# An RWKV-style block on one core: K's input handed over in halves, and a new order of work in the first two steps

**Profiler page.** The page is one execution under the profiler, slowest core; times in us unless marked ns, Lnnn a source line. Parts: engine busy times, 40 slices in busy tenths (PEclk is TensorE's granted clock), DMA queues, the critical chain, the costliest instruction groups (busy, mean ns, idle before and its releaser), DMA issues.

```text
span 1553.3 us, 50424 instructions
## 1 busy us (share of the span) xinstructions
PE 1506.1 (97%) x22156; PEld 1093.0 (70%) x22156; DVE 895.1 (58%) x1990; ACT 516.0 (33%) x910; POOL 592.3 (38%) x512
## 2 busy tenths in 40 slices
PE   8998999999999999999999999999999999999888
PEld 7876866767777676866767677676776767777564
DVE  3556566465665646666465655645666466554542
ACT  1323423333342233423323332233423323332332
POOL 3344426144262433526144262433525244262331
PEclk9999999999999999999999999999999999999899
DMA  7011102011020201102011010201102011010110
GB/s 294 25 36 41 40 7 74 16 39 53 26 62 6 67 26 36 53 6 75 16 40 52 27 53 14 67 26 36 55 5 75 17 39 52 13 60 8 54 32 27
DMA packets 56442, 68.01 MB, mean 44 GB/s; under 512 B 23264, under 2 KB 40032, under 8 KB 55200
## 3 DMA queue, kind: packets, MB, share of 16 engines
q1 hardware_dynamic: 56224, 64.79, 13.7%
HBM read 43.75 MB, written 8.39 MB: 34 GB/s over the span
## 4 chain that ended last, share of the span: by engine, by line
PE 81%; DVE 12%; POOL 3%; issue 1%; SPq 1%; ACT 1%; DMA 0%; DVEq 0%; ACTq 0%; POOLq 0%
PE pair L1174 30%; PE pair L1182 20%; PE at_ps L1103 4%; PE at_ps L1096 3%; PE pair L1190 3%; DVE x L729 2%; PE att_ps L1165 2%; POOL x L497 2%; PE pair L1263 2%; PE pair L1227 2%; DVE cu L642 2%; PE pair L1265 2%; PE att_ps L1152 1%; PE pair L1206 1%; PE pair L1251 1%
## 5 line engine op out<-in xcount | busy, mean ns | idle before, releaser
L1174 PE MATMUL pair<-x,wts 128*128 128x256 f32 x2016 | 459.4, 382 | 8.2 <-POOL x L497 8.1
L1174 PEld LDWEIGHTS pair<-x,wts 128*128 128x128 f32 x2016 | 374.6, 190 | 63.9 <-ACT zt L945 9.0
L497 POOL TENSOR_TENSOR x<-x,xnT 128x1024 f32<-128x1024 f32 x79 | 171.8, 2175 | 296.2 <-DVE x L729 296.2
L729 DVE SCALAR_TENSOR_TENSOR x<-pair,vecs,sx 128x256 f32<-128x256 f32 x316 | 130.6, 476 | 194.4 <-PE pair L1206 91.5
L926 ACT ACTIVATE at<-at_ps 128x512 f32<-128x512 f32 x128 | 76.0, 594 | 291.8 <-PE at_ps L1103 254.2
L1174 PE MATMUL pair<-yT,wts 128*128 128x256 f32 x512 | 119.0, 386 | 1.5 <-DVE yT L817 1.5
L1182 PE MATMUL pair<-wts,cen 128*128 128x512 f32 x240 | 111.2, 605 | 3.3 <-DVE x L729 2.5
L1103 PE MATMUL at_ps<-rm,kc 128*16 128x128 f32 (+1 forms) x2048 | 111.6, 276 | 2.1 <-issue 2.1
L1182 PE MATMUL pair<-wts,yT 128*128 128x512 f32 x240 | 110.9, 605 | 1.6 <-POOL yT L535 1.6
L1182 PE MATMUL pair<-wts,sx 128*128 128x512 f32 x240 | 109.1, 598 | 0.0
L1174 PEld LDWEIGHTS pair<-yT,wts 128*128 128x128 f32 x512 | 95.9, 192 | 16.8 <-DVE gT L761 3.0
(11 more groups left out here) (207 smaller groups left out, 2485.4 us busy)
## 6 DMA issues: line engine op xcount, KB each, us to landing
rm<-rst SPq DMA_DIRECT2D x1024, 12.0 KB, 1.8
xu<-in_x SPq DMA_DIRECT2D x16, 512.0 KB
wts<-in_wts SPq DMA_DIRECT2D x8, 1024.0 KB, 14.1
kvs<-in_s SPq DMA_DIRECT2D x32, 256.0 KB, 3.2
s<-in_s SPq DMA_DIRECT2D x32, 256.0 KB, 3.2
x<-in_x SPq DMA_DIRECT2D x15, 512.0 KB, 4.2
out<-sx SPq DMA_DIRECT2D x15, 512.0 KB, 2.9
prev<-in_prev SPq DMA_DIRECT2D x32, 4.0 KB, 4.0
```

The costliest lines, as they stand in the source:

```text
L497: gp.tensor_tensor(t, t, xnT[:, :, :, 1:L1].rearrange("p g b t -> p (g b) t"), ALU.add).then_inc(x5_ready, 1)
L729: last = ve.scalar_tensor_tensor(seqs(mixed(name, a), g), ps[:, :, g * L:(g + 1) * L], vecs[:, vec, g:g + 1], seqs(sx, g), ALU.add, ALU.mult)
L1174: last = pe.matmul(ps[:, g // 2, TB * (g % 2):TB * (g % 2 + 1)], wts[:, m, k, g * P:(g + 1) * P], source[:, k, :], start=(k == 0), stop=(k ...
```

**Timings so far.**

| | us |
|---|---|
| median of three runs | 1555.5 (1555.2 to 1555.78) |
| the profiled execution, its own time | 1555.13 |
| span that the profile shows of it | 1553.3 |
| TensorE busy in that span | 1506.1 (97%) |
| VectorE, ScalarE, GpSimd busy | 895.1, 516.0, 592.3 |

**Task.**

```python
xn = _ln(x, ln1_w, ln1_b)
sx = _token_shift(xn, state[:, i1])
xxx = jnp.tanh((xn + sx * maa_x) @ maa_w1).reshape(b, l, 5, 1, EXTRA_MAA)
xxx = jnp.matmul(xxx, maa_w2).reshape(b, l, 5, E)
x5 = xn[:, :, None] + sx[:, :, None] * (maa_stack + xxx)
w = jnp.exp(-jnp.exp(time_decay + jnp.tanh(x5[:, :, 1] @ decay_w1) @ decay_w2))
r, k, v = x5[:, :, 3] @ Wr.T, x5[:, :, 0] @ Wk.T, x5[:, :, 2] @ Wv.T    # then by heads
g = jax.nn.silu(x5[:, :, 4] @ Wg.T)
def step(s, rkvw):
    a = k_t[:, :, :, None] * v_t[:, :, None, :]
    out = jnp.einsum('bhk,bhkd->bhd', r_t, u * a + s)
    return (a + w_t[:, :, :, None] * s, out)
```

**Change tried.** It has three parts. K's input is handed over in halves: VectorE signals after two of the four groups, GpSimd adds in two instructions, and `k.0` goes over input groups in its outer loop, so that its first half reads only groups 0 and 1. In step -1 and step 0 (first block): the loads `S0` and `M1` go ahead of the load `x`, and r·u·k of `chain1` is taken out of it and put ahead of `c1v_0` on VectorE; `kv0` goes ahead of `mixV`. In step 1 (second block): `attb1` and `kv0` go ahead of `mixV` on VectorE, and `c02_1` goes ahead of `A1` on TensorE. Buffers of `c02_1` and `c1v_1` in these steps are changed to fit.

```diff
+BANK_SECOND = {0: BANK | {"c02_1": 1, "c1v_1": 0}, 1: BANK | {"c02_1": 1}}
...
+           1: ["kt0", "V7", "mixWV", "kv0", "A0", "aT1", "V0", "c02_1", "A1", "V1", "c1v_1"] + PE_ORDER[PE_ORDER.index("A2"):],
...
 DVE_EDGE = {-1: ["mixK", "mixW", "mixR", "ln1_stats", "ln1", "mixV", "chain0", "mixG", "chain0b", "chain0c", "xT", "g",
-                 "c02_0", "c1v_0", "chain1"],
-            0: ["mixV", "kv0", "mixW", "c02_1", "c1v_1", "chain1b", "chain1c", "mixK", "mixR", "kv1", "attb0",
+                 "c02_0", "bonv1", "c1v_0", "pairs1"],
+            0: ["kv0", "mixV", "mixW", "c02_1", "c1v_1", "chain1b", "chain1c", "mixK", "mixR", "kv1", "attb0",
...
+            1: ["attb1", "kv0", "mixV", "mixW"] + DVE_ORDER[DVE_ORDER.index("gn_sum"):],
...
+SP_EDGE = {-1: ["x", "F0", "M0", "S0+"],
+           0: ["M1", "x", "F1", "M2", "M3", "out", "x2", "S1", "M4", "M5", "F0", "M6", "M7", "M0"],
...
+                    t = mixed(name, a)[:, :, :].rearrange("p g (b t) -> p (g b) t", b=NB)
+                    old = xnT[:, :, :, 1:L1].rearrange("p g b t -> p (g b) t")
+                    if name == "mixK":
+                        gp.wait_ge(mixk_half, a.count(1, 1))
+                        gp.tensor_tensor(t[:, 0:TB // 64, :], t[:, 0:TB // 64, :], old[:, 0:TB // 64, :], ALU.add)\
+                          .then_inc(x5k_half, 1)
+                        t, old = t[:, TB // 64:, :], old[:, TB // 64:, :]
                     gp.wait_ge(mix_ready, a.count(5, turn_no(name, a) + 1))
...
+            def columns_k(ps, source, whole):
+                for k in range(G):
+                    if k == G // 2:
+                        pe.wait_ge(x5_ready, whole)
+                    for g in range(2):
+                        last = pe.matmul(ps[:, 0, TB * g:TB * (g + 1)], wts[:, WK, k, g * P:(g + 1) * P],
+                                         source[:, k, :], start=(k == 0 and g == 0), stop=(k == G - 1),
+                                         skip_group_check=True)
+                return last
...
+                    if name == "k" and part == 0:
+                        pe.wait_ge(x5k_half, a.count(1, 1))
+                        last = columns_k(ps, mixed(mix, a), whole)
```

More of the change, by code:

```diff
@@ L61 @@
     "xT": 2, "h": 2,
-    "chain1": 1, "chain1b": 0, "chain1c": 0, "chain0": 1, "chain0b": 1, "chain0c": 1, "rch1": 0, "rch1b": 0, "rch0": 1, "rch0b": 1,
+    "bonv1": 1, "pairs1": 1, "chain1": 1, "chain1b": 0, "chain1c": 0, "chain0": 1, "chain0b": 1, "chain0c": 1, "rch1": 0, "rch1b": 0, "rch0": 1, "rch0b": 1,
     "ln1_stats": 2, "ln1": 2, "ln2_stats": -1, "ln2": -1, "att1": -1, "att0": 0,
@@ L112 @@
              LAST + 1: ["ln2_stats@1", "wv"]}
-SP_LAST = {LAST: ["S0", "M1", "F1", "x2@0", "x2@1", "M2", "M3", "M4", "out", "x2", "S1", "M5", "M6", "M7"],
+SP_EDGE = {-1: ["x", "F0", "M0", "S0+"],
+           0: ["M1", "x", "F1", "M2", "M3", "out", "x2", "S1", "M4", "M5", "F0", "M6", "M7", "M0"],
+           LAST: ["S0", "M1", "F1", "x2@0", "x2@1", "M2", "M3", "M4", "out", "x2", "S1", "M5", "M6", "M7"],
            LAST + 1: ["out", "out@0", "out@1"]}
@@ L252, in build @@
         wts_in = [sem(f"wts_in{m}") for m in range(8)]
+        mixk_half, x5k_half = sem("mixk_half"), sem("x5k_half")
         s0_in, kvm_ready, decayed = sem("s0_in"), sem("kvm_ready"), sem("decayed")
@@ L301, in build @@
         for step_ in range(-2, NBLK + 2):
-            names_ = BANK
+            names_ = BANK_SECOND.get(step_, BANK)
             if step_ == -1:
@@ L379, in step @@
             def step(i, at_):
-                for name in SP_LAST.get(i, SP_ORDER if i < LAST else []):
+                for name in SP_EDGE.get(i, SP_ORDER if i < LAST else []):
                     if "@" in name:
@@ L395, in step @@
                             load_first(at_.plus(AHEAD[name]), b)
+                    elif name == "S0+":
+                        load_s0(at_.plus(1), 0)
                     elif name in ("S0", "S1"):
@@ L494, in stage @@
                 elif name in MIXES:
+                    t = mixed(name, a)[:, :, :].rearrange("p g (b t) -> p (g b) t", b=NB)
[5 more added lines that the diff above has]
+                        t, old = t[:, TB // 64:, :], old[:, TB // 64:, :]
                     gp.wait_ge(mix_ready, a.count(5, turn_no(name, a) + 1))
-                    t = mixed(name, a)[:, :, :].rearrange("p g (b t) -> p (g b) t", b=NB)
-                    gp.tensor_tensor(t, t, xnT[:, :, :, 1:L1].rearrange("p g b t -> p (g b) t"),
-                                     ALU.add).then_inc(x5_ready, 1)
+                    gp.tensor_tensor(t, t, old, ALU.add).then_inc(x5_ready, 1)
                 elif name in ("rch0", "rch1"):
@@ L593, in chain @@
                 t2p = t2[:, :].rearrange("p (f q) -> p f q", q=2)
-                if part == 0:
+                if part in ("all", "bonv"):
                     ve.wait_ge(k_ready, blk.count(1, 1))
@@ L605, in chain @@
                     last.then_inc(kchain, 1)
+                    if part == "bonv":
+                        return
+                if part in ("all", "pairs"):
                     if blk.past(2 * NBON, NBON * b):
@@ L731, in stage @@
                             vecs[:, vec, g:g + 1], seqs(sx, g), ALU.add, ALU.mult)
+                        if name == "mixK" and g == 1:
+                            last.then_inc(mixk_half, 1)
                     last.then_inc(mix_ready, 1)
                 elif name in ("chain0", "chain1"):
-                    chain(a, int(name[5]), 0)
+                    chain(a, int(name[5]), "all")
+                elif name in ("bonv1", "pairs1"):
+                    chain(a, 1, name[:-1])
                 elif name in ("chain0b", "chain1b"):
@@ L1257, in stage @@
                         pe.wait_ge(wts_in[m], 16)
-                    pe.wait_ge(x5_ready, a.count(5, turn_no(mix, a) + 1))
-                    last = columns(ps, m, mixed(mix, a), part)
+                    whole = a.count(5, turn_no(mix, a) + 1)
+                    if name == "k" and part == 0:
+                        pe.wait_ge(x5k_half, a.count(1, 1))
+                        last = columns_k(ps, mixed(mix, a), whole)
+                    else:
+                        pe.wait_ge(x5_ready, whole)
+                        last = columns(ps, m, mixed(mix, a), part)
                 elif name in ("c02_0", "c02_1"):
```

**Predicted.** TensorE, busy 97%, was taken to bound the kernel, so only ending its waits helps. 5.04 + 0.50 + 1.93 + 0.98 = 8.45 us off the median 1555.5 gave 1547.0, range 1544 to 1551.

**Outcome.** About level: a run takes 0.32% less time than it did.

The changed kernel takes 1549.5 us in the median of six runs (1547.9 to 1553.1), the kernel before on the same chips 1555.6: ratio 0.9968, 95% interval 0.9956 to 0.9979, or 5.0 us less (3.3 to 6.8); the medians themselves differ by 6.1. The profiled execution took 1550.78 us, 4.35 less than the one of before. The forecast was 1547.0.

The account below looks back on a forecast made before the run.

Parts of the forecast that it names:

- the first rival: Step 1: clock falls behind the new wait before A2, onto v.0 and v.1, costing 1.5 to 3.4 us; chance 0.27.
- Part 1: k.0's wait for GpSimd: input in halves leaves zt binding; 0.42 us a step in twelve steps, 0.50 in step 0.
- The costs taken as zero: In k.0: a second wait in its middle and changing target place every matmul; zero, bounds 0.1 us each a step.
- that rival: k.0: zt does not bind, so 0.2 us more in twelve steps, 2.4 in all, giving 1544.6; chance 0.10.
- Part 2: Steps -1 and 0: V0 1.85 us earlier, A2 1.93 us earlier, held by M2 on the queue; gain 1.93 us.
- Part 3: Step 1: aT1 starts 1.8 us earlier, but M2 holds A2, so 0.98 us come through; bounds 0.2 and 1.75.
- The argument against it: Step 0: a wait of 2.17 us left the clock up, A2 there running 46 short matmuls in 0.57 us.

Follow-up runs that it names:

- e1: The kernel before with only K's input in halves, all orders as before: ratio 0.9967, 5.1 us less.
- e8: The changed kernel with one tanh of a single column ahead of E3 on ScalarE in every step: ratio 0.9955.
- e3: The kernel before with only the new order of loads, r·u·k and kv0 in steps -1 and 0: ratio 0.9988, 1.9 us less.
- e12: The changed kernel as it is, measured once more: ratio 0.9961.
- e4: The kernel before with only the step 1 change, attb1 and kv0 ahead of mixV, c02_1 ahead of A1: ratio 1.0014, 2.2 us more.
- e6: The changed kernel with six matmuls without use ahead of A2 in step 1, inside the wait for M2: ratio 0.9978.

**Why the prediction was right, and where it was wrong.**

- **Faster, and in the range**: 1549.5 lies between 1544 and 1551; the likeliest value, 1547.0, was 2.5 us too low. It is the first rival (the clock, 1548.5 to 1550.4) that came true, not the forecast; the range held because it took that rival in.
- **Part 1** was right in mechanism and, in the steady steps, in size: with `e1`, 0.46 us less before `k.0` and 0.04 more in it, 0.42 a step as forecast; the gap behind `zt` is 0.05 us for the 0.10 read from step 1. The costs taken as zero are 0.01 and 0.03, of bounds of 0.1 each. That `zt` does bind is shown by `e8`, where `k.0` comes earlier once `zt` does; that rival would have had it otherwise.
- **Part 2** was right in time, 1.9 us alone (forecast 1.93, interval 0.3 to 3.4), but not in how it comes about, and that the two agree so closely is luck. `A2` was to be held 0.7 us by `M2`; after the change it isn't held, and in `e3` for 0.29. `V0` starts 2.31 us earlier, not 1.85, and `A1` stands 1.17 us (0.84 in `e3`) in its middle, for which the profile shows no releaser; all nine traces with part 2 have such a stop in `A1` of step 0 (0.67 to 1.49), none of the five without. From `A0` to `A2` of step 0 it takes 8.69 us for 9.87, 1.2 less and not 1.93. At `k.0` of step 0 the lead of both parts is 2.10 us, where 1.93 + 0.50 was forecast.
- **Part 3 is the step that failed.** Its first half held: from `kv0` to `A2` it takes 12.45 us for 13.63, 1.18 less where 0.98 was forecast, with the wait for `M2` (2.09) and the one at `c1v_1` (0.81) as forecast. What failed is "so only 0.98 us come through": the clock was taken to stay up behind the new wait, and from `A2` to `A3` it takes 1.64 us more (1.30 in `e12`, 2.56 in `e4`). Instead of 0.98 us less, part 3 costs 2.2 us alone (0.2 to 4.2), of which 1.6 stand in step 1 (23.51 for 21.90). The term of the rival, 1.5 to 3.4 us, was about right; its chance, 0.27, was too low. The argument against it was the wait of 2.17 us in step 0 that left the clock up. That was the wrong row to lean on: the row of step 1 itself showed the clock down after a wait of the same length. The rival was not whole either. It has the lower clock meet sparse work before the change, but it met the dense products of `c02_1` as well (3.86 us, now 2.15). So the change did not add a fall of the clock, it moved one. From `kv0` to `A2` TensorE's work got 2.6 us shorter (8.05 for 10.67); 1.2 of that came through at `A2` and the rest went into waits, while what `v.0` and `v.1` then lost was taken up by no wait. With the clock up all the way, in `e6`, the stretch takes 21.00 us for 21.90, 0.9 less and so close to the forecast, in one trace. The Trainium skill, "TensorE: Matmul & The Clock Gate", "HAM oscillation — how this bites in real kernels", describes the like: a wait for data, there of some 3 to 5 us, throttles the clock, and the next tile of matmuls starts cold. The trace agrees, though after a shorter wait, of 2.09 us: PEclk is 0.57 from 155 to 159 us. `e6` shows that work in the wait keeps the products at 7.17 us.
- **The sum**: 8.45 us was forecast and 5.0 came by the ratio. Of the 3.5 between them part 3 makes 3.2 (2.2 more instead of 0.98 less) and part 1 0.4 (5.1 for 5.54). This split goes by the middle values; the interval of each part is 3 to 4 us wide. For the loss in step 2 no term was in the sum, and none is needed: `e12` doesn't have it.

**What to carry to other kernels.**

Before a wait is moved, look at what holds the work behind its new place. In the kernel before, the lower clock fell on `A1` and `c02_1`, ahead of `A2`, whose rows landed only 1.0 us before it started; behind the moved wait it fell on `v.0` and `v.1`, with no such slack behind them, and cost 1.3 to 2.6 us. Time won ahead of a transfer that doesn't move becomes a wait. Time each part of a change alone: here two parts win 7.6 us together, and the third, which looked like a gain, costs 2.2 alone, with an interval that only just leaves out zero. When one releaser of a wait is taken away, name the next one and see whether it too can be moved: moving the table load cost one small instruction and gave 0.14 us a step in the trace.

**What the runs showed of the hardware that was not expected.**

- VectorE's `tensor_scalar` in `gn_sum` (L806) takes 0.195 us in most steps. In step 1 it took 1.14 before the change, and 1.72 after it, while GpSimd's second addition ran until 149.96 (timeline):

```profile
145.64 4.32 POOL L512 TENSOR_TENSOR x<-x,xnT 128x1024 f32<-128x1024 f32 x2 [7.09 <-DVE x L746]
...
148.29 1.72 DVE L806 TENSOR_SCALAR gsum<-gsum 128x64 f32<-128x64 f32 x1
```

  It ends at 150.01, with the addition (before, the two ended at 151.80 and 151.75), and so holds up the `c02_1` and `c1v_1` of VectorE for which TensorE waits 0.81 us. The Trainium skill, "SBUF — State Buffer", "Who interferes with whom", has a rule that fits: VectorE in a mode that uses two ports, which `tensor_scalar` can enter, shares a pair of ports with GpSimd; whoever issues first has the pair for its whole instruction, and the other waits in full. No run here separates it from another cause.
- Groups of masked matmuls stand some 0.7 to 1.9 us in their middle without a releaser, for times that differ between executions of the same kernel (in step 2 0.91 and 1.84 us). The one in `A1` of step 0 comes with part 2 every time. What makes them was not tried.
- Whether the clock falls behind a wait differs between executions of the same kernel. The product of step 15 whose 5.18 us gave the rival its price took 3.69 in the first trace of the changed kernel and 5.18 in `e12`, behind waits of 1.53 and 1.54.
- Alternating between two places in PSUM with every matmul costs about 0.01 us over the whole of `k.0`, and a wait that is already met 0.03.
